# The softmax of three attention layers: the row maximum subtracted in PSUM by TensorE, the exponentials reading PSUM, and the first tile's turned probabilities copied by VectorE

## The chip, the cores and the metric

The kernel runs as one program on the 8 cores of one Trainium2 chip. Each core works on its own 4 of the 32 sequences and talks to no other core. The time is that of the slowest core, in device microseconds (us). The profile is that of core 1, the slowest of the profiled execution.

## The reference

Six layers follow one another, each closed by a residual and a layer norm. A is linear attention, B is causal cross attention, C is a mixture of two shared and four routed feed-forward experts, D is causal self attention with rotary positions, E is cross attention with a key mask and a relative position bias, and F is one feed-forward expert with a gate. There are 64 positions, 128 features and 16 heads of 8. The three softmax attentions (B, D and E) all compute this:

```
scores = q k^T (* 1/sqrt(8) in B and D) + mask (+ bias in E)
attn   = exp(scores - max(scores)) / sum(exp(scores - max(scores)))
out    = (attn v) Wo
x      = layernorm(x + out)
```

## The kernel before, in words

A core holds 256 tokens as T = 2 tiles of 128, where a tile is two sequences. The 16 heads are cut into HALVES = 2 halves of 8. So one attention layer has four units (tile, half), written (0,0), (0,1), (1,0) and (1,1), and each unit's scores fill one PSUM bank `ps_s[t][half]` of 128 x 512 fp32: 8 heads times 64 keys. All order is written by hand: every engine has its own instruction list, which it runs in that order, and semaphores join the lists.

In each attention layer TensorE first writes the mask into the banks and adds the scores on top (`scores`, line 399), for (0,0), (0,1), (1,0) and (1,1). After that comes `attention_body` (line 463). VectorE takes the maximum of each row (`maximum`, L904) and subtracts it on the way from PSUM to the SBUF tile `shifted` (`shift`, L911). ScalarE takes the exponential of `shifted` into `probs` (`exponentiate`, L698). TensorE turns `probs` with four 128 x 128 transposes per unit into `ps_t[half]` (`turn_probs`, L427), ScalarE copies the result to `probsT` (`take_probsT`, L703), and TensorE multiplies by the values with 16 small matmuls a tile (`attend`, L436). A column of ones beside the values gives the sums. Once both halves of a tile have been attended, VectorE takes the reciprocal of the sums and divides (`divide_heads`, L845 and L847), TensorE turns the heads (`turn_heads`, L443), ScalarE copies them (`take_headsT`), and TensorE adds the output projection to the residual (`open_out`, L447, and `project_out`, L451). Then come the layer norm and the next layer.

Since `ps_t` has one bank for each half, the turn of (1,half) may only overwrite it after the copy of (0,half). `keep_busy` (L292) are matmuls on zeros that fill waits. The lists of the two engines around the softmax are these:

```
VectorE: max(0,0) shift(0,0) max(0,1) shift(0,1) max(1,0) max(1,1) shift(1,0) shift(1,1)
ScalarE: exp(0,0) exp(0,1) copy(0,0) copy(0,1) exp(1,0) exp(1,1) copy(1,0) copy(1,1)
```

The feed-forward layers keep their hidden blocks `h` in the memory of `shifted`.

## Time and profile before

| | |
|---|---|
| three runs | 103.96, 104.04, 104.54 us; median 104.04 |
| the profiled execution, its time | 103.94 us |
| its span (first to last instruction, core 1) | 102.2 us |
| spans of the 8 cores | 98.1 to 102.2 us |
| busy: TensorE, VectorE, ScalarE, GpSimd | 85.1, 49.5, 46.2, 25.4 us |

An engine's busy time says little on its own, as each layer waits for other things. What is read below are three stretches of core 1: layer B from about 21 us, layer D from about 65 us and layer E from about 79 us. A record of a matmul shows its start and a modelled end; matmuls overlap, so the distance between two starts is the time that TensorE's queue needs for one. "x4" merges four records, and their time then runs from the first start to the last end. An fp32 matmul with 512 columns of scores shows as several records.

### The profile page before, as it was taken

The numbers are of one execution on the slowest core, as the hardware profiler recorded it, in microseconds if no ns is written. First come the engines' busy times: TensorE is split into PE (matmuls) and PEld (weight loads), VectorE is DVE, ScalarE is ACT, GpSimd is POOL, SyncE is SP. The second block draws the span as 40 slices with busy tenths as digits, with TensorE's granted clock in tenths as the row PEclk, the third lists the DMA queues.
The fourth block names the chain that finished last, engine by engine and source line by source line (L and its number), as shares of the span: only waits on it lengthen the run. The fifth ranks groups of instructions, "written<-read, shape, count | busy, mean of one in ns | idle before, by whom it ended". The sixth has DMA issues, their size and how long they took to land.

```text
span 102.2 us, 1931 instructions; the slowest of 8 cores (98.1 to 102.2 us)
## 1 busy us (share of the span) xinstructions
PE 85.1 (83%) x733; PEld 61.4 (60%) x733; DVE 49.5 (48%) x165; ACT 46.2 (45%) x109; POOL 25.4 (25%) x39
## 2 busy tenths in 40 slices
PE   6934099999899999999999998759999979979700
PEld 2513075333788889999999875228855348837600
DVE  0106409629826159212022659998251795441271
ACT  5006019734851875775554022658412258355200
POOL 7201037440002200180000213992031000034630
PEclk9995555999999999999999999999999999999996
DMA  2989999999000000000000000000000000000001
GB/s 47 116 108 293 319 338 329 343 278 235 36 0 6 0 0 0 3 6 0 0 0 0 0 0 0 6 0 0 0 6 0 0 0 0 0 6 0 0 0 55
DMA packets 2735, 6.46 MB, mean 63 GB/s; under 512 B 291, under 2 KB 1445, under 8 KB 2726
## 3 DMA queue, kind: packets, MB, share of 16 engines
q1 hardware_dynamic: 2582, 6.14, 22.5%
q10 hardware_dynamic: 144, 0.20, 0.6%
q8 instruction: 6, 0.10, 0.4%
q14 instruction: 3, 0.02, 0.1%
HBM read 6.21 MB, written 0.13 MB: 62 GB/s over the span
## 4 chain that ended last, share of the span: by engine, by line
PE 52%; DVE 22%; DMA 10%; POOL 5%; ACT 4%; issue 3%; SPq 2%; POOLq 1%
PE ps_s L529 10%; DMA pb<-in_pack_b 10%; PE ps_m L436 7%; PE ps_s L549 5%; DVE shifted L911 4%; DVE row_max L904 4%; PE ps_t L427 4%; PE ps_m L549 3%; POOL g_exp L1088 3%; PE ps_s L358 3%; DVE k_heads_D L897 3%; PE ps_s L292 2%; POOL rstd L1071 2%; DVE x_new L877 2%; PE ps_s L413 2%
## 5 line engine op out<-in xcount | busy, mean ns | idle before, releaser
L1071 POOL TENSOR_TENSOR rstd<-var_eps,minus_half 128x1 f32<-128x1 f32 x12 | 6.6, 552 | 45.8 <-DVE var_eps L858 31.2
L753 ACT ACTIVATE shifted<-ps_s,pc 128x256 f32<-128x256 f32 x28 | 13.0, 474 | 8.7 <-PE ps_s L529 8.7
L529 PE MATMUL ps_s<-xT,w_ff 128*128 128x256 f32 x56 | 15.9, 384 | 0.0
L904 DVE TENSOR_REDUCE row_max<-ps_s 128x8 f32<-128x512 f32 x12 | 8.0, 684 | 4.8 <-PE ps_s L413 4.7
L292 PE MATMUL ps_s<-nothing 128*128 128x512 bf16 x27 | 9.4, 449 | 0.9 <-POOL nothing L1124 0.9
L698 ACT ACTIVATE probs<-shifted 128x512 f32<-128x512 f32 x12 | 7.3, 630 | 4.9 <-DVE shifted L911 4.9
L529 PEld LDWEIGHTS ps_s<-xT,w_ff 128*128 128x128 f32 x56 | 8.8, 191 | 0.5 <-ACT shifted L753 0.3
L427 PE MATMUL ps_t<-pa,probs 128*128 128x128 f32 x48 | 7.3, 285 | 2.1 <-ACT probs L698 2.1
L427 PEld LDWEIGHTS ps_t<-pa,probs 128*128 128x128 f32 x48 | 5.0, 140 | 6.0 <-ACT probs L698 4.0
L911 DVE TENSOR_TENSOR shifted<-ps_s,row_max 128x512 f32<-128x512 f32 x12 | 8.0, 686 | 0.2
L549 PEld LDWEIGHTS ps_s<-w_ff,shifted 128*128 128x128 f32 x48 | 7.2, 191 | 0.6
L703 ACT COPY probsT<-ps_t 128x512 f32<-128x512 f32 x12 | 6.7, 585 | 1.5 <-PE ps_t L427 1.3
L549 PE MATMUL ps_s<-w_ff,shifted 128*128 128x128 f32 x48 | 7.3, 274 | 0.0
L413 PE MATMUL ps_s<-k_heads_B,qT 64*64 64x512 f32 x32 | 6.0, 608 | 0.0
L549 PEld LDWEIGHTS ps_m<-w_ff,shifted 128*128 128x128 f32 x32 | 4.8, 191 | 0.4
L1121 POOL TENSOR_TENSOR rel_lo<-probs,rel_hi 128x512 fp32r<-128x512 f32 x2 | 2.5, 1269 | 9.6 <-ACT rel_hi L673 9.6
L292 PEld LDWEIGHTS ps_s<-nothing 128*128 128x128 bf16 x27 | 2.9, 116 | 3.2 <-issue 1.6
L549 PE MATMUL ps_m<-w_ff,shifted 128*128 128x128 f32 x32 | 4.9, 274 | 0.0
L845 DVE RECIPROCAL den_inv<-ps_m 128x16 f32<-128x16 f32 x6 | 1.5, 258 | 6.5 <-PE ps_m L436 6.5
L327 PE MATMUL ps_s<-ctxT,pb 128*128 128x256 f32 x4 | 2.4, 707 | 2.6 <-DMA pb<-in_pack_b 2.6
L983 DVE SCALAR_TENSOR_TENSOR y_C<-ps_m,g_weights,y_C 128x128 f32<-128x128 f32 x4 | 1.2, 347 | 5.9 <-PE ps_m L549 5.9
L549 PEld LDWEIGHTS ps_t<-w_ff,shifted 128*128 128x128 f32 x32 | 3.9, 192 | 0.1
(166 smaller groups left out, 156.2 us busy)
## 6 DMA issues: line engine op xcount, KB each, us to landing
w_ff<-in_w_experts SPq DMA_DIRECT2D x7, 512.0 KB, 11.9
pc<-in_pack_c SPq DMA_DIRECT2D x1, 605.0 KB, 10.5
pb<-in_pack_b SPq DMA_DIRECT2D x1, 578.0 KB, 9.9
b<-in_b_rows SPq DMA_DIRECT2D x1, 448.0 KB, 15.3
pa<-in_pack_a ACTq DMA_DIRECT2D x1, 192.5 KB, 3.1
pa<-in_pack_a SPq DMA_DIRECT2D x1, 140.0 KB, 7.5
xT<-in_xT SPq DMA_DIRECT2D x1, 128.0 KB, 2.9
bkv<-in_bkv_lin SPq DMA_DIRECT2D x1, 128.0 KB, 6.2
```

Of the source, the lines that this page charges most:

```text
L292: pe.matmul(bank_[:], nothing[:].broadcast_to([P, P]), nothing[:].broadcast_to([P, 512]), start=True, stop=True)
L413: mm = pe.matmul(ps_s[t][half][batch(b), :], q[rows_, batch(b)], k_heads[lay.name][rows_, t * BT + b, :, :], start=False, stop=True, skip_ ...
L427: mm = pe.transpose(ps_t[half][:, i * P:(i + 1) * P], probs[:, t, first:first + 2, :], ident)
L436: mm = pe.matmul(ps_m[t][batch(b), i * 2 * HV:(i + 1) * 2 * HV], probsT[:, t, i, batch(b)], v_heads[lay.name][:, t * BT + b, i, :], start= ...
L529: pe.matmul(h_bank[j % 3][:, 0:N], w1(e, j % FB), xT[:, 1 + 3 * f, :], start=True, stop=True)\
L549: mm = pe.matmul(acc_bank[group][t][:, t * D:(t + 1) * D], h[:, k % RING, tok(t)], w2(e, j % FB), start=first and (t == 0 or group == NE), ...
L698: act.activation(probs[:, t, some, :], shifted[:, t, some, :], ACT.Exp, scale=HD**-0.5 if lay is not LAYER_E else 1.0).then_inc(s_exp, 1)
L703: act.copy(probsT[:, t, half * PAIRS:(half + 1) * PAIRS, :], ps_t[half][:])\
L753: act.activation(h[:, k % RING, :], h_bank[j % 3][:, 0:N], ACT.Relu if f == 0 else ACT.Gelu, bias=bias[:, j:j + 1]).then_inc(s_h, 1)
L904: dve.tensor_reduce(row_max[:, t, half * HH:(half + 1) * HH], ps_s[t][half][:].rearrange("p (h k) -> p h k", k=S), AX.X, ALU.max).then_inc ...
L911: dve.tensor_tensor(shifted[:, t, some, :], ps_s[t][half][:].rearrange("p (h k) -> p h k", k=S), row_max[:, t, some].unsqueeze(2).broadcas ...
L1071: pool.tensor_tensor(rstd[:, t, :], var_eps[:, t, :], minus_half[:], ALU.pow).then_inc(s_rstd, 1)
```

## The change

Three things change in `attention_body`, in all of the layers B, D and E.

- `shift` and the tile `shifted` are gone. In their place TensorE runs one more matmul per unit, `lower`: minus the identity (`minus_r`, fp32r, made once by GpSimd) times the row maxima, each repeated over its 64 keys, added to the scores in their bank. `row_max` is written as fp32r. The exponentials read the bank in PSUM and wait for `lower`. `h` has memory of its own.
- VectorE, not ScalarE, copies the turned probabilities of tile 0; ScalarE runs its four exponentials in a row.
- TensorE's list is written in another order: the four `lower` stand between the turns, both `keep_busy` of the body are gone, the turn of (1,0) comes ahead of the attends of tile 0, and the attends of tile 1 are split around `open_out(0)` and `turn_heads(0)`.

```diff
@@ -121,6 +121,7 @@
 
         id16 = sb("id16", [P, P], BF16)
         ident_r = sb("ident_r", [P, P], F32R)
+        minus_r = sb("minus_r", [P, P], F32R)
         causal = sb("causal", [P, S], BF16)
         select = sb("select", [BT, P], BF16)
         key_neg = sb("key_neg", [BT, T, S], BF16)
@@ -145,8 +146,7 @@
         rotating = sb("rotating", [P, 2, T, 2, P])
         straight, turned = rotating[:, 0], rotating[:, 1]
         qkT = sb("qkT", [P, T, 2, P])
-        row_max = sb("row_max", [P, T, H])
-        shifted = sb("shifted", [P, T, H, S])
+        row_max = sb("row_max", [P, T, H], F32R)
         probs = sb("probs", [P, T, H, S])
 
         rel = probs[:, 1]
@@ -167,7 +167,7 @@
         xT_bias = sb("xT_bias", [P, N])
 
 
-        h = shifted[:].rearrange("p t h s -> p (t h s)")[:, 0:RING * N].rearrange("p (r n) -> p r n", r=RING)
+        h = sb("h", [P, RING, N])
         g_max, g_sum, g_inv = (sb(n, [P, T]) for n in ("g_max", "g_sum", "g_inv"))
         g_shifted, g_exp, g_probs = (sb(n, [P, T, NR]) for n in ("g_shifted", "g_exp", "g_probs"))
         g_equal = sb("g_equal", [P, T, NE, NE])
...
@@ -337,7 +337,7 @@
                     at = k * H
                     if at % 512 == 0:
 
-                        pe.wait_ge(s_shifted, LAYER_B.unit(at // 512, 1 - at // 512))
+                        pe.wait_ge(s_exp, LAYER_B.unit(at // 512, 1 - at // 512))
                     for b in range(BT):
                         mm = pe.matmul(rel_bank[at // 512][batch(b), at % 512:at % 512 + KEYS * H],
                                        W("buckets")[:, S - 1 - k:2 * S - 1 - k], W("rel_bias"), start=True, stop=True)
@@ -415,6 +415,13 @@
                                    skip_group_check=True)
                 mm.then_inc(s_scores, 1)
 
+            def lower(lay, t, half):
+
+                pe.wait_ge(s_max, lay.unit(t, half))
+                pe.matmul(ps_s[t][half][:].rearrange("p (h k) -> p h k", k=S), minus_r[:],
+                          row_max[:, t, half * HH:(half + 1) * HH].unsqueeze(2).broadcast_to([P, HH, S]),
+                          start=False, stop=True, skip_group_check=True).then_inc(s_lowered, 1)
+
             def turn_probs(lay, t, half):
 
                 pe.wait_ge(s_exp, lay.unit(t, half))
@@ -464,20 +471,22 @@
 
 
                 n = lay.norm + 1
+                lower(lay, 0, 0)
+                lower(lay, 0, 1)
                 turn_probs(lay, 0, 0)
-                keep_busy(ps_s[0][0], 1)
+                lower(lay, 1, 0)
                 turn_probs(lay, 0, 1)
-                keep_busy(ps_s[0][0], 1)
+                lower(lay, 1, 1)
+                turn_probs(lay, 1, 0)
                 attend(lay, 0, 0)
                 attend(lay, 0, 1)
-                turn_probs(lay, 1, 0)
                 turn_probs(lay, 1, 1)
+                attend(lay, 1, 0)
+                open_out(lay, 0)
                 turn_heads(lay, 0)
-                attend(lay, 1, 0)
                 attend(lay, 1, 1)
-                open_out(lay, 0)
+                open_out(lay, 1)
                 project_out(lay, 0)
-                open_out(lay, 1)
                 turn_heads(lay, 1)
                 if following:
                     mask(following, 0, 0)
@@ -576,6 +585,7 @@
             project(LAYER_B, 0)
             turn_x(0, 1)
 
+            pe.wait_ge(s_minus_r, 1)
             pe.wait_ge(s_vBE, 2 * T)
             pe.wait_ge(s_kT, 2)
             masks(LAYER_B, 1)
@@ -694,8 +704,8 @@
 
             def exponentiate(lay, t, half):
                 some = slice(half * HH, (half + 1) * HH)
-                act.wait_ge(s_shifted, lay.unit(t, half))
-                act.activation(probs[:, t, some, :], shifted[:, t, some, :], ACT.Exp,
+                act.wait_ge(s_lowered, lay.unit(t, half))
+                act.activation(probs[:, t, some, :], ps_s[t][half][:].rearrange("p (h k) -> p h k", k=S), ACT.Exp,
                                scale=HD**-0.5 if lay is not LAYER_E else 1.0).then_inc(s_exp, 1)
 
             def take_probsT(lay, t, half):
@@ -716,8 +726,6 @@
             def attention_body(lay, following=None):
                 exponentiate(lay, 0, 0)
                 exponentiate(lay, 0, 1)
-                take_probsT(lay, 0, 0)
-                take_probsT(lay, 0, 1)
                 exponentiate(lay, 1, 0)
                 exponentiate(lay, 1, 1)
                 take_probsT(lay, 1, 0)
@@ -904,23 +912,18 @@
                 dve.tensor_reduce(row_max[:, t, half * HH:(half + 1) * HH],
                                   ps_s[t][half][:].rearrange("p (h k) -> p h k", k=S), AX.X, ALU.max).then_inc(s_max, 1)
 
-            def shift(lay, t, half):
-
-                dve.wait_ge(s_max, lay.unit(t, half))
-                some = slice(half * HH, (half + 1) * HH)
-                dve.tensor_tensor(shifted[:, t, some, :], ps_s[t][half][:].rearrange("p (h k) -> p h k", k=S),
-                                  row_max[:, t, some].unsqueeze(2).broadcast_to([P, HH, S]), ALU.subtract)\
-                    .then_inc(s_shifted, 1)
+            def take_probsT(lay, t, half):
+                dve.wait_ge(s_turned, lay.unit(t, half))
+                dve.tensor_copy(probsT[:, t, half * PAIRS:(half + 1) * PAIRS, :],
+                                ps_t[half][:].rearrange("p (i n) -> p i n", n=P)).then_inc(s_probsT[half], 1)
 
             def attention_body(lay):
                 maximum(lay, 0, 0)
-                shift(lay, 0, 0)
                 maximum(lay, 0, 1)
-                shift(lay, 0, 1)
                 maximum(lay, 1, 0)
                 maximum(lay, 1, 1)
-                shift(lay, 1, 0)
-                shift(lay, 1, 1)
+                take_probsT(lay, 0, 0)
+                take_probsT(lay, 0, 1)
                 n = lay.norm + 1
                 y = [ps_t[t][:, 0:D] for t in range(T)]
                 divide_heads(0, lay)
@@ -1074,6 +1077,7 @@
 
                 pool.wait_ge(s_pa, 16)
                 pool.tensor_copy(id16[:], ident)
+                pool.tensor_scalar(minus_r[:], ident, -1.0, None, ALU.mult).then_inc(s_minus_r, 1)
                 pool.wait_ge(s_pb, 16)
                 pool.tensor_copy(causal[:], W("causal")).then_inc(s_const, 1)
                 pool.tensor_copy(ident_r[:], ident)
```

TensorE's list in layer E, before: from the last scores to `project_out(0)` and `open_out(1)` (L427 turns probabilities, L436 attends, L443 turns heads, L292 is the filler).

```order
L413 MATMUL ps_s<-k_heads_B,qT 64x512 x6
L427 MATMUL ps_t<-pa,probs 128x128 x4
L292 MATMUL ps_s<-nothing 128x512
L427 MATMUL ps_t<-pa,probs 128x128 x4
L292 MATMUL ps_s<-nothing 128x512
L436 MATMUL ps_m<-v_heads_E,probsT 64x18 x16
L427 MATMUL ps_t<-pa,probs 128x128 x8
L443 MATMUL ps_m<-pa,heads 128x128
L436 MATMUL ps_m<-v_heads_E,probsT 64x18 x16
L447 MATMUL ps_t<-pa,xT 128x128
L451 MATMUL ps_t<-pc,headsT 128x128
L447 MATMUL ps_t<-pa,xT 128x128
```

TensorE's list at the same place in the changed kernel (L421 is `lower`, L434 turns probabilities, L443 attends, L454 is `open_out`, L450 turns heads).

```order
L413 MATMUL ps_s<-k_heads_B,qT 64x512 x6
L421 MATMUL ps_s<-row_max,minus_r 128x512 x2
L434 MATMUL ps_t<-pa,probs 128x128 x4
L421 MATMUL ps_s<-row_max,minus_r 128x512
L434 MATMUL ps_t<-pa,probs 128x128 x4
L421 MATMUL ps_s<-row_max,minus_r 128x512
L434 MATMUL ps_t<-pa,probs 128x128 x4
L443 MATMUL ps_m<-v_heads_E,probsT 64x18 x16
L434 MATMUL ps_t<-pa,probs 128x128 x4
L443 MATMUL ps_m<-v_heads_E,probsT 64x18 x8
L454 MATMUL ps_t<-pa,xT 128x128
L450 MATMUL ps_m<-pa,heads 128x128
```

Two `lower` stand right behind all of the scores, and the third and fourth behind one group of turns each; B and D have the same rows. VectorE's list in layer E, before:

```order
L904 TENSOR_REDUCE row_max<-ps_s 128x8
L911 TENSOR_TENSOR shifted<-ps_s,row_max 128x512
L904 TENSOR_REDUCE row_max<-ps_s 128x8
L911 TENSOR_TENSOR shifted<-ps_s,row_max 128x512
L904 TENSOR_REDUCE row_max<-ps_s 128x8 x2
L911 TENSOR_TENSOR shifted<-ps_s,row_max 128x512 x2
L845 RECIPROCAL den_inv<-ps_m 128x16
```

VectorE's list at the same place in the changed kernel (L912 is the maximum, L917 the copy of the turned probabilities):

```order
L912 TENSOR_REDUCE row_max<-ps_s 128x8 x4
L917 COPY probsT<-ps_t 128x512 x2
L853 RECIPROCAL den_inv<-ps_m 128x16
L855 TENSOR_TENSOR heads<-ps_m,den_inv 128x128
L853 RECIPROCAL den_inv<-ps_m 128x16
```

The four maxima now follow each other, the four subtractions are gone, and two copies stand between the maxima and the reciprocal.

## Rows read from the trace of the kernel before

**Rows 1.** the page: first line, part 1 (busy), part 4 (chain by line)

```profile
span 102.2 us, 1931 instructions; the slowest of 8 cores (98.1 to 102.2 us)
...
PE 85.1 (83%) x733; PEld 61.4 (60%) x733; DVE 49.5 (48%) x165; ACT 46.2 (45%) x109; POOL 25.4 (25%) x39
...
PE ps_s L529 10%; DMA pb<-in_pack_b 10%; PE ps_m L436 7%; PE ps_s L549 5%; DVE shifted L911 4%; DVE row_max L904 4%; PE ps_t L427 4%; PE ps_m L549 3%; POOL g_exp L1088 3%; PE ps_s L358 3%; DVE k_heads_D L897 3%; PE ps_s L292 2%; POOL rstd L1071 2%; DVE x_new L877 2%; PE ps_s L413 2%
```

**Rows 2.** chain of waits that ended last, layer E: start, us, what

```profile
88.61 0.15 PE ps_m L443
```

**Rows 3.** timeline of layer E, all engines; in brackets the idle time before

```profile
79.82 0.69 DVE L904 TENSOR_REDUCE row_max<-ps_s 128x8 f32<-128x512 f32 x1 [2.48 <-PE ps_s L413]
...
81.27 0.63 ACT L698 ACTIVATE probs<-shifted 128x512 f32<-128x512 f32 x1 [0.78 <-DVE shifted L911]
...
81.98 0.66 PE L427 MATMUL ps_t<-pa,probs 128*128 128x128 f32 x4
...
84.07 0.59 ACT L703 COPY probsT<-ps_t 128x512 f32<-128x512 f32 x1 [0.27 <-PE ps_t L427]
...
84.18 1.18 PE L436 MATMUL ps_m<-v_heads_E,probsT 128*64 128x18 f32 x32
...
85.28 1.14 PE L427 MATMUL ps_t<-pa,probs 128*128 128x128 f32 x8
...
86.61 1.14 PE L436 MATMUL ps_m<-v_heads_E,probsT 128*64 128x18 f32 x32
...
87.68 0.49 PE L447 MATMUL ps_t<-pa,xT 128*128 128x128 f32 x2
...
88.00 0.39 PE L451 MATMUL ps_t<-pc,headsT 128*128 128x128 f32 x2
...
88.45 0.31 PE L443 MATMUL ps_m<-pa,heads 128*128 128x128 f32 x1
```

**Rows 4.** timeline of layer B: first exponential, last scores, second turn of heads

```profile
23.76 0.63 ACT L698 ACTIVATE probs<-shifted 128x512 f32<-128x512 f32 x1 [0.68 <-DVE shifted L911]
...
23.95 0.60 PE L413 MATMUL ps_s<-k_heads_B,qT 64*64 64x512 f32 x2
...
30.94 0.31 PE L443 MATMUL ps_m<-pa,heads 128*128 128x128 f32 x1
```

**Rows 5.** timeline of layer D: first maximum, last scores, exponential, turn

```profile
65.36 0.68 DVE L904 TENSOR_REDUCE row_max<-ps_s 128x8 f32<-128x512 f32 x1
...
66.31 0.59 PE L413 MATMUL ps_s<-k_heads_D,qkT 64*64 64x512 f32 x1
...
66.86 0.63 ACT L698 ACTIVATE probs<-shifted 128x512 f32<-128x512 f32 x1 [1.20 <-DVE shifted L911]
...
73.88 0.32 PE L443 MATMUL ps_m<-pa,heads 128*128 128x128 f32 x1
```

**Rows 6.** timeline of TensorE, layer E: start, us, engine, line, operation, tiles, count

```profile
79.18 0.60 PE L413 MATMUL ps_s<-k_heads_B,qT 64*64 64x512 f32 x2
79.70 0.38 PE L371 MATMUL ps_m<-xT,pc 128*128 128x128 f32 x1
...
81.46 0.59 PE L413 MATMUL ps_s<-k_heads_B,qT 64*64 64x512 f32 x2
...
87.53 0.22 PE L436 MATMUL ps_m<-v_heads_E,probsT 128*64 128x18 f32 x2
```

**Rows 7.** timeline of TensorE between D and E: fp32r, and what follows

```profile
74.44 0.50 PE L358 MATMUL ps_s<-rel_hi,ident_r 128*128 128x512 f32 x1
74.78 0.39 PE L358 MATMUL ps_s<-rel_lo,ident_r 128*128 128x512 f32 x1
75.01 0.27 PE L451 MATMUL ps_t<-pc,headsT 128*128 128x128 f32 x1
```

**Rows 8.** instructions that write exp_q: ns min/median/max, starts, form

```profile
L635 ACT ACTIVATE exp_q<-ps_m,pa x1: 454/454/454, 8.8 to 8.8; 128x256 f32<-128x256 f32 x1
```

**Rows 9.** windows: busy time by engine in layer D, clock granted, DMA

```profile
64.90:67.74 2.84, 1.47 (x9) 0.48 (x9) 2.77 (x7) 1.35 (x4) 2.84 (x3) 1.00 0.00 0
```

More of the change, by code:

```diff
@@ L193, in build @@
         s_b2_in = sem("s_b2_in")
-        s_nothing, s_zeros, s_warm, s_minus_half, s_const, s_base_e = names(
-            "nothing", "zeros", "warm", "minus_half", "const", "base_e")
+        s_nothing, s_zeros, s_warm, s_minus_r, s_minus_half, s_const, s_base_e = names(
+            "nothing", "zeros", "warm", "minus_r", "minus_half", "const", "base_e")
         s_rel_mm, s_rel, s_rel_hi, s_rel_lo = names("rel_mm", "rel", "rel_hi", "rel_lo")
@@ L205, in build @@
         s_rope_mul = [sem(f"s_rope_mul{t}") for t in range(T)]
-        s_proj, s_q, s_scores, s_max, s_shifted, s_exp, s_turned = names(
-            "proj", "q", "scores", "max", "shifted", "exp", "turned")
+        s_proj, s_q, s_scores, s_max, s_lowered, s_exp, s_turned = names(
+            "proj", "q", "scores", "max", "lowered", "exp", "turned")
         s_probsT = [sem(f"s_probsT_half{half}") for half in range(HALVES)]
```

## The prediction, made before the changed kernel had run

> **What bounds the kernel now.** The page first: of a span of 102.2 us TensorE is busy for 85.1, VectorE for 49.5 and ScalarE for 46.2, and in the chain that ended last the subtraction (L911) and the maximum (L904) on VectorE hold 4% each [rows 1]. That makes VectorE look like the bound of the softmax. But a share of the chain says what the time was spent on, not what comes back when it goes, so I read the timeline of each attention layer. The chain passes through the second turn of heads, `turn_heads(1)` [rows 2]. What comes after it (projection, layer norm, next scores) keeps its order and its parts, so a layer costs what the start of that instruction moves by. The before-times to compare with:
>
> - E: first exponential at 81.27, `turn_heads(1)` at 88.45, that is 7.18 later [rows 3].
> - B: 23.76 and 30.94, again 7.18 [rows 4].
> - D: 66.86 and 73.88, that is 7.02 [rows 5].
>
> So I split the question for each layer: by how much does the first exponential move, and how long is it from there to `turn_heads(1)`?
>
> **The first exponential.** Before, it needs the maximum and the subtraction of unit (0,0) alone. Now it needs `lower(0,0)`, and that stands in TensorE's list behind all the scores, those of tile 1 included. The maximum of (0,0) ends at 79.82 + 0.69 = 80.51 in E [rows 3], while TensorE starts its last pass of scores only at 81.46 [rows 6]. From the start of a last pass to a full-array matmul behind it TensorE takes 0.52 (79.18 to 79.70 [rows 6]). So `lower(0,0)` starts at 81.98, 1.4 us after its maximum is there.
>
> No trace of before shows `lower`: 512 columns of fp32r, one value repeated 64 times. The nearest are the fp32r matmuls of the bias, also 512 columns: the first, whose weights come just ahead of it, takes 0.50 to its end and 0.34 to the next; the second 0.39 and 0.23 [rows 7]. The ends are 0.39 and 0.50. I take 0.50 for `lower(0,0)` (first behind the scores) and 0.45 for `lower(1,0)`. Were the repeated fp32r values read in two passes as fp32 is, a scores pass of 512 columns prices that at about 0.9; that is a rival below. PSUM to the next engine takes 0.04 (79.18 + 0.60 to 79.82 [rows 3, 6]).
>
> E: 81.98 + 0.50 + 0.04 = 82.52 against 81.27, **1.25 later**. B has the same geometry: last pass at 23.95, so 23.95 + 0.52 + 0.54 = 25.01 against 23.76, **1.25 later**. In D VectorE is late with building the keys and the first maximum starts at 65.36, ends 66.04; the last pass starts at 66.31 [rows 5]. The two halves run side by side there, so the way to the next matmul lies between 0 and 0.52; I take 0.32. 66.31 + 0.32 + 0.54 = 67.17 against 66.86, **0.31 later**.
>
> **From there to the second turn of heads.** An exponential from PSUM of this size isn't in the trace. From SBUF it takes 0.63, the copy of the same 128 x 512 from PSUM 0.59 [rows 3]. An exponential of 256 from PSUM with a bias column took 0.454 [rows 8]; with 0.59/512 for each further element, 0.75 is an outer bound. It is nearest to the copy: 0.60, ends 0.59 and 0.75. The Trainium skill (VectorE: DVE Perf Modes, the TRN2 errata) puts ScalarE 52 of its cycles, 43 ns, lower from PSUM than from SBUF; by that page 0.63 becomes 0.59 and the sum of this case some 0.06 less.
>
> In E, all on the path:
>
> - exp(0,0) 82.52 to 83.12, and 0.08 to TensorE (81.27 + 0.63 to 81.98 [rows 3]): the turn of (0,0) starts at 83.20. A group of four turns takes 0.49 of the queue (eight end 0.48 later than four, 1.14 against 0.66 [rows 3]).
> - `lower(1,0)` at 83.69, end 84.14, exp(1,0) 84.18 to 84.78, turn(1,0) at 84.86. Between lie exp(0,1) from 83.03 (exponentials overlap a little), the turn of (0,1) from about 84.0 and `lower(1,1)` from about 84.5; they fit, with about 0.1 to spare.
> - From 84.86 TensorE doesn't wait: turn(1,0) 0.49, both attends of tile 0 1.10 (84.18 to 85.28), turn(1,1) 0.49, attend(1,0) 0.58, `open_out(0)` 0.32 (87.68 to 88.00), turn of heads 0.12, attend(1,1) 0.66 to its end. An attend of one half is half of the starts, 86.61 to 87.53, less the switch, 0.44, plus 0.14 to the next instruction (87.53 to 87.68) or 0.22 to its end [rows 3, 6]. Sum 3.76: the end is at 88.62.
> - reciprocal, division and waits as before: 86.61 + 1.14 = 87.75 to 88.45 is 0.70 [rows 3]. `turn_heads(1)` at 89.32.
>
> From the first exponential that is 6.80 where it was 7.18: **0.38 saved** in E and B, and 7.02 - 6.80 = **0.22 saved** in D.
>
> What is hidden. VectorE's copies, priced at 0.69 as its read of the same 512 from PSUM (79.82 [rows 3]), run at 83.90 to 84.59 and 84.71 to 85.40; turn(1,0) wants the first at 84.86, attend(0,1) the second at about 85.9. Without that cover, each 0.1 of copy beyond costs 0.1. The three last maxima run while TensorE does scores. ScalarE's copy of (1,1) ends about 0.1 before attend(1,1) wants it: the thinnest cover. GpSimd makes `minus_r` while it would wait for the second weight pack. `h` in its own memory moves nothing, as nothing waited for `shifted`. Queued behind the waiting `lower(0,0)` is all of TensorE's layer, so its delay passes to both other engines.
>
> **Sum.** B 1.25 - 0.38 = +0.87, D 0.31 - 0.22 = +0.09, E +0.87: **+1.8 us**. Against the profiled execution's 103.94 that is 105.8, and that execution lies 0.10 under the median 104.04, so 105.8 to 105.9; I say 105.8. The VectorE gain is real (12 subtractions of about 0.69 leave it), but 6 of the 12 had stood on the path, and two `lower`, each with an exponential behind it, stand there now, the first of them held back by scores that it doesn't need.
>
> **Rivals.**
>
> - *Faster.* The chain read as a budget: were `lower(0,0)` able to go right after its maximum, the first exponential in E would start at 80.51 + 0.05 + 0.54 = 81.10 (0.05 for the way to TensorE, between the 0.04 and 0.08 of the others), 0.17 earlier, and with the 0.38 a layer would gain 0.55; D: 66.04 + 0.59 = 66.63, 0.23 earlier, gain 0.45. Sum -1.55, 102.4 us. For it speaks VectorE's 4% [rows 1]; against it stands the order of the list. It decides if the exponential in B and E comes less than about 0.4 late. Chance 7%.
> - *No change.* Low ends everywhere (`lower` 0.39 twice, 0.59 for the exponential twice, nothing between D's last pass and `lower`) give 1.8 - 3 x 0.19 - 0.32 = +0.9, so it would also need TensorE to save another 0.4 or more in its three stretches of 3.76. Chance 6%.
> - *The clock.* The fillers are gone. The Trainium skill (TensorE: Matmul & The Clock Gate, HAM oscillation) warns of a stream of matmuls with gaps falling to the slow clock. The trace has such a place: D from 64.90 to 67.74, TensorE busy 1.47 of 2.84 us, and the clock stayed at full, 2.4 GHz, 1.00 [rows 9]. The new gaps (one of about 0.6 a layer, 82.6 to 83.2) are smaller. At 1.2 GHz through one layer its 3.76 doubles, so about 109.6 us. Chance 3%.
> - *`lower` in two passes*, 0.9 for 0.48 on two of them a layer: +2.5, 108.3 us. Chance 3%.
>
> **Numbers.** The forecast case, slower by 0.9 to 2.8 us, has 81%. Its low end is the +0.9 above; its high end has 0.75 for the exponentials, 6 x 0.15 = 0.9 more: 106.7. With 0.2 for the spread of the runs the range is 104.8 to 106.9, and the 19% of rivals are left out. A measurement of this kernel tells 0.5%, 0.52 us, from no change. Faster 7%, same 6%, slower 87%.
>
> **What would show it.** In the profile of the changed kernel: `lower(0,0)` within 0.1 of the last scores pass plus 0.52, its maximum done over 1 us before in B and E; exponentials near 0.60 each; TensorE without a wait from turn(1,0) to attend(1,1); `turn_heads(1)` 0.9 later in B and E against the same layer's first scores, and 0.1 in D; clock at 1.00 throughout. The prediction is wrong if scores of tile 1 don't hold `lower(0,0)`, if the copy to `probsT` by VectorE takes over 1 us, or if `lower` costs unlike a bias matmul.

## The result: 2% slower, and the profile after

The changed kernel takes 106.29 us (median of 4 runs, 105.94 to 106.77) against 104.18 us for the kernel before on the same chip: a ratio of 1.0219, 95% interval 1.0185 to 1.0252. The forecast was 105.8 us in a range of 104.8 to 106.9. Here and below a ratio leaves out the executions in the slow state, in which cores ran at a lower granted clock, and a median is that of all executions, so the two needn't agree where a kernel has many such executions. The profiled execution's span is 104.1 us on core 1, where that of before was 102.2 [rows 1].

The page of the changed kernel, its first lines and the granted clock:

```profile
span 104.1 us, 1932 instructions; the slowest of 8 cores (100.7 to 104.1 us)
...
PE 87.9 (84%) x739; PEld 62.6 (60%) x739; DVE 45.9 (44%) x159; ACT 43.5 (42%) x103; POOL 26.0 (25%) x40
...
PEclk9999755999999999999999999999999999999975
```

TensorE is busy for 2.8 us more, VectorE for 3.6 less. The clock stands at full, 2.4 GHz, from the 8th slice almost to the end. The next rows are the timeline of layer E, to be read against [rows 3].

```profile
79.70 1.07 PE L413 MATMUL ps_s<-k_heads_B,qT 64*64 64x512 f32 x4
...
80.82 0.69 DVE L912 TENSOR_REDUCE row_max<-ps_s 128x8 fp32r<-128x512 f32 x1 [2.47 <-PE ps_s L413]
...
82.99 0.70 PE L421 MATMUL ps_s<-row_max,minus_r 128*128 128x512 f32 x2
83.51 1.09 ACT L708 ACTIVATE probs<-ps_s 128x512 f32<-128x512 f32 x2 [2.01 <-PE ps_s L421]
...
84.16 0.66 PE L434 MATMUL ps_t<-pa,probs 128*128 128x128 f32 x4 [0.47 <-ACT probs L708]
...
84.57 0.46 PE L421 MATMUL ps_s<-row_max,minus_r 128*128 128x512 f32 x1
...
84.86 1.35 DVE L917 COPY probsT<-ps_t 128x512 f32<-128x512 f32 x2 [0.72 <-PE ps_t L434]
...
85.07 1.25 ACT L708 ACTIVATE probs<-ps_s 128x512 f32<-128x512 f32 x2 [0.48 <-PE ps_s L421]
...
85.72 0.66 PE L434 MATMUL ps_t<-pa,probs 128*128 128x128 f32 x4
...
86.31 1.11 PE L443 MATMUL ps_m<-v_heads_E,probsT 128*64 128x18 f32 x32
...
88.52 0.49 PE L454 MATMUL ps_t<-pa,xT 128*128 128x128 f32 x2
...
89.04 0.65 PE L443 MATMUL ps_m<-v_heads_E,probsT 128*64 128x18 f32 x16
...
90.37 0.33 PE L450 MATMUL ps_m<-pa,heads 128*128 128x128 f32 x1
```

Layer E's scores now begin at 79.70, where before they began at 78.70. From there the first exponential comes after 3.81 us (before 81.27 - 78.70 = 2.57), and `turn_heads(1)` after 10.67 (before 9.75). `lower(0,0)` starts at 82.99, 1.5 us after its maximum has ended (80.82 + 0.69), right behind the scores, as forecast. The exponentials that read PSUM take 0.60 (two in 1.09, so they start 0.49 apart).

The same reading on all eight cores, in each layer from the first matmul of its scores to three later starts, median of the cores whose clock stayed at full in that layer (us, worked out from the starts in the traces; the last column is the sum of the three layers' ways to `turn_heads(1)` less that of before):

| kernel | first exponential B, D, E | first attend B, D, E | `turn_heads(1)` B, D, E | sum |
|---|---|---|---|---|
| before | 2.58, 3.64, 2.58 | 5.48, 6.39, 5.49 | 9.76, 10.66, 9.76 | 0 |
| changed | 3.81, 4.03, 3.81 | 6.61, 6.83, 6.61 | 10.68, 10.90, 10.68 | +2.08 |
| early_lower | 2.95, 4.03, 2.95 | 6.56, 6.83, 6.56 | 10.63, 10.89, 10.62 | +1.96 |
| lower_twice | 4.02, 4.32, 4.02 | 7.04, 7.34, 7.04 | 11.10, 11.40, 11.10 | +3.42 |
| after_old_order | 3.81, 4.10, 3.81 | 5.92, 6.21, 5.92 | 10.30, 10.60, 10.30 | +1.02 |
| early_old_order | 2.95, 4.03, 2.95 | 5.91, 6.14, 5.91 | 10.25, 10.52, 10.25 | +0.84 |
| copies_on_act | 3.81, 4.03, 3.81 | 7.53, 7.75, 7.53 | 11.60, 11.82, 11.60 | +4.84 |
| before_no_filler | 2.57, 3.58, 2.57 | 5.27, 6.14, 5.27 | 9.76, 10.61, 9.76 | -0.05 |
| one_lower | 2.57, 3.64, 2.57 | 5.05, 6.02, 5.05 | 9.54, 10.51, 9.54 | -0.59 |
| one_lower_mixed | 2.57, 3.58, 2.57 | 5.05, 5.96, 5.05 | 9.57, 10.47, 9.56 | -0.58 |
| one_lower_filled | 2.57, 3.53, 2.57 | 5.05, 5.91, 5.05 | 9.70, 10.55, 9.69 | -0.24 |

Where the attends are split between other work, the first attend is that of (0,0). Between the layers nothing moves: from `turn_heads(1)` of B to the scores of D it is 32.28 before and 32.29 after, from D to E 4.81 and 4.83, and from E's to the end 13.71 both times. So the whole loss lies in the three stretches, +0.92, +0.24 and +0.92, and its sum of 2.08 fits the measured difference of 2.1.

The figure for D needs care. In D the cores of one execution fall into two groups: `turn_heads(1)` comes after 10.55 or 10.66 before, and after 10.90 or 11.06 in the changed kernel. More cores of before are in the late group and more of the changed kernel in the early one, so the medians compare unlike cores. Like with like, D loses 0.35 or 0.40, and the sum is 2.2; the ratio's interval allows 1.9 to 2.6. The same holds for the other rows: their D, and so their sum, is uncertain by up to 0.16. Why there are two groups wasn't found.

### The profile page after: what moved, and what is told of

Same layout as the page of the kernel before. It is cut to its first block, busy times and chain, and to the rows that moved or that the text cites. A ratio compares the mean times of both kernels' runs of the same rounds, so it can differ in the third digit from the quotient of the medians.

```text
span 104.1 us, 1932 instructions; the slowest of 8 cores (100.7 to 104.1 us)
## 1 busy us (share of the span) xinstructions
PE 87.9 (84%) x739; PEld 62.6 (60%) x739; DVE 45.9 (44%) x159; ACT 43.5 (42%) x103; POOL 26.0 (25%) x40
## 3 DMA queue, kind: packets, MB, share of 16 engines
q1 hardware_dynamic: 2582, 6.14, 22.1%
HBM read 6.21 MB, written 0.13 MB: 61 GB/s over the span
## 4 chain that ended last, share of the span: by engine, by line
PE 66%; DVE 11%; DMA 9%; POOL 4%; issue 2%; ACT 2%; SPq 2%; POOLq 1%; ACTq 0%
PE ps_s L538 10%; DMA pb<-in_pack_b 9%; PE ps_s L413 7%; PE ps_t L434 7%; PE ps_m L443 6%; PE ps_s L558 5%; PE ps_m L558 3%; PE ps_s L292 3%; POOL g_exp L1092 3%; PE ps_s L358 3%; DVE k_heads_D L905 3%; PE ps_s L421 2%; PE ps_s L327 2%; PE ps_s L330 2%; PE ps_t L454 2%
## 5 line engine op out<-in xcount | busy, mean ns | idle before, releaser
L761 ACT ACTIVATE h<-ps_s,pc 128x256 f32<-128x256 f32 x28 | 13.0, 476 | 8.6 <-PE ps_s L538 8.6
L912 DVE TENSOR_REDUCE row_max<-ps_s 128x8 fp32r<-128x512 f32 x12 | 7.7, 685 | 6.3 <-PE ps_s L413 6.2
L708 ACT ACTIVATE probs<-ps_s 128x512 f32<-128x512 f32 x12 | 6.8, 597 | 7.3 <-PE ps_s L421 7.1
L434 PE MATMUL ps_t<-pa,probs 128*128 128x128 f32 x48 | 7.7, 282 | 1.6 <-ACT probs L708 1.5
L292 PE MATMUL ps_s<-nothing 128*128 128x512 bf16 x21 | 7.4, 483 | 0.9 <-POOL nothing L1128 0.9
L558 PEld LDWEIGHTS ps_s<-w_ff,h 128*128 128x128 f32 x48 | 7.2, 191 | 0.6
L434 PEld LDWEIGHTS ps_t<-pa,probs 128*128 128x128 f32 x48 | 5.3, 140 | 3.9 <-ACT probs L708 3.7
L558 PE MATMUL ps_s<-w_ff,h 128*128 128x128 f32 x48 | 7.3, 274 | 0.0
L558 PEld LDWEIGHTS ps_m<-w_ff,h 128*128 128x128 f32 x32 | 4.8, 191 | 0.4
L917 DVE COPY probsT<-ps_t 128x512 f32<-128x512 f32 x6 | 4.0, 692 | 2.2 <-PE ps_t L434 2.2
L421 PE MATMUL ps_s<-row_max,minus_r 128*128 128x512 f32 x12 | 4.9, 447 | 0.0
L558 PE MATMUL ps_m<-w_ff,h 128*128 128x128 f32 x32 | 4.9, 274 | 0.0
L292 PEld LDWEIGHTS ps_s<-nothing 128*128 128x128 bf16 x21 | 2.4, 124 | 3.4 <-issue 1.9
L558 PEld LDWEIGHTS ps_t<-w_ff,h 128*128 128x128 f32 x32 | 3.9, 192 | 0.1
```

Source lines behind the costliest of these rows:

```text
L292: pe.matmul(bank_[:], nothing[:].broadcast_to([P, P]), nothing[:].broadcast_to([P, 512]), start=True, stop=True)
L421: pe.matmul(ps_s[t][half][:].rearrange("p (h k) -> p h k", k=S), minus_r[:], row_max[:, t, half * HH:(half + 1) * HH].unsqueeze(2).broadca ...
L434: mm = pe.transpose(ps_t[half][:, i * P:(i + 1) * P], probs[:, t, first:first + 2, :], ident)
L558: mm = pe.matmul(acc_bank[group][t][:, t * D:(t + 1) * D], h[:, k % RING, tok(t)], w2(e, j % FB), start=first and (t == 0 or group == NE), ...
L708: act.activation(probs[:, t, some, :], ps_s[t][half][:].rearrange("p (h k) -> p h k", k=S), ACT.Exp, scale=HD**-0.5 if lay is not LAYER_E ...
L761: act.activation(h[:, k % RING, :], h_bank[j % 3][:, 0:N], ACT.Relu if f == 0 else ACT.Gelu, bias=bias[:, j:j + 1]).then_inc(s_h, 1)
```

## The experiments

Each was measured beside the kernel before (median 103.99 to 104.03 us in the three sets). In copies_on_act, before_no_filler and before_new_order most or all executions had cores at the low clock, so their medians and ratios are read as "well above", not as a size; the sizes come from the layers that ran at full clock.

**early_lower**: is it the scores of tile 1 ahead of `lower(0,0)`?

```diff
+            lower(LAYER_B, 0, 0)
             for half in range(HALVES):
                 scores(LAYER_B, 1, half)
...
+                    lower(following, 0, 0)
                     for half in range(HALVES):
                         scores(following, 1, half)
...
-                lower(lay, 0, 0)
+                if lay is LAYER_D:
+                    lower(lay, 0, 0)
```

> The changed kernel with lower(0,0) ahead of tile 1's scores in B and E (D as it is). Queue theory: what costs is that the first exponential starts 1.24 us late in B and E, because lower(0,0) stands behind tile 1's scores. Then the first exponential comes about 0.85 us earlier in each of the two and the time falls by about 1.7, to 104.6 us. Work theory: TensorE bounds the layer and four lower add about 1.2 us of its time; the first exponential comes as much earlier, but the scores of tile 1, the other lower and the turns end when they did, so turn_heads(1) moves by under 0.2 a layer and the time stays at about 106.1 us.

Measured: 106.21 us, ratio 1.0203 (1.0177 to 1.0229). The first exponential does come 0.86 earlier in B and E, and the layer gains 0.05. The timeline of its layer E (core 6, scores from 79.96) shows why:

```profile
79.96 1.08 PE L413 MATMUL ps_s<-k_heads_B,qT 64*64 64x512 f32 x4
...
82.39 0.48 PE L421 MATMUL ps_s<-row_max,minus_r 128*128 128x512 f32 x1
...
82.81 1.09 PE L413 MATMUL ps_s<-k_heads_B,qT 64*64 64x512 f32 x8
82.91 0.60 ACT L711 ACTIVATE probs<-ps_s 128x512 f32<-128x512 f32 x1 [1.15 <-PE ps_s L421]
...
83.82 0.48 PE L421 MATMUL ps_s<-row_max,minus_r 128*128 128x512 f32 x1
...
84.14 0.60 PE L434 MATMUL ps_t<-pa,probs 128*128 128x128 f32 x4
84.34 0.60 ACT L711 ACTIVATE probs<-ps_s 128x512 f32<-128x512 f32 x1 [0.83 <-PE ps_s L421]
...
85.96 0.63 PE L434 MATMUL ps_t<-pa,probs 128*128 128x128 f32 x4
...
90.59 0.33 PE L450 MATMUL ps_m<-pa,heads 128*128 128x128 f32 x1
```

The scores of tile 1, which had been under way since shortly after (0,1), now wait for `lower(0,0)`, and so does `lower(0,1)` behind them (82.81 to 83.82). The second exponential starts 84.34 - 79.96 = 4.38 after the scores' begin, while in the changed kernel it was 83.51 + 0.49 - 79.70 = 4.30. The turn of (0,0) stands behind `lower(0,1)` in the list, so it starts 4.18 after the scores' begin where it was 4.46, and the turn of (1,0) at 6.00 where it was 6.02: the gain of the first exponential is not handed on. The queue theory falls in this form: the first exponential's lateness is visible, but taking it away moves the end by 0.05 only.

**lower_twice**: what does one `lower` cost on the path?

```diff
-                pe.matmul(ps_s[t][half][:].rearrange("p (h k) -> p h k", k=S), minus_r[:],
-                          row_max[:, t, half * HH:(half + 1) * HH].unsqueeze(2).broadcast_to([P, HH, S]),
-                          start=False, stop=True, skip_group_check=True).then_inc(s_lowered, 1)
+                for _ in range(2):
+                    mm = pe.matmul(ps_s[t][half][:].rearrange("p (h k) -> p h k", k=S), minus_r[:],
+                                   row_max[:, t, half * HH:(half + 1) * HH].unsqueeze(2).broadcast_to([P, HH, S]),
+                                   start=False, stop=True, skip_group_check=True)
+                mm.then_inc(s_lowered, 1)
...
-                pool.tensor_scalar(minus_r[:], ident, -1.0, None, ALU.mult).then_inc(s_minus_r, 1)
+                pool.tensor_scalar(minus_r[:], ident, -0.5, None, ALU.mult).then_inc(s_minus_r, 1)
```

> The changed kernel with each lower as two matmuls by minus one half of the identity, so twelve more of the same kind. Queue theory: only lower(0,0) and lower(1,0) lie on the path, at 0.23 to 0.34 us each: +0.6 a layer, about +1.7, 108.0 us. Work theory, with TensorE without a gap: all four count, +1.2 a layer, about +3.4, 109.7 us.

Measured: 107.63 us, ratio 1.0328 (1.0295 to 1.0361), +1.3 over the changed kernel; the layers say +1.34. Per layer it is 0.42, 0.50 and 0.42 by the medians, and 0.42 in D too with like cores compared: two times 0.21, the distance between `lower` that follow each other with the same weights (four end 0.43 later than two, 1.13 against 0.70). Its layer E (core 6, scores from 80.43):

```profile
83.72 1.13 PE L422 MATMUL ps_s<-row_max,minus_r 128*128 128x512 f32 x4
84.46 1.09 ACT L710 ACTIVATE probs<-ps_s 128x512 f32<-128x512 f32 x2 [2.23 <-PE ps_s L422]
...
87.47 1.11 PE L445 MATMUL ps_m<-v_heads_E,probsT 128*64 128x18 f32 x32
```

The first exponential comes 4.03 after the scores' begin, 0.22 later than in the changed kernel, and the first attend 7.04, 0.43 later. So one `lower` lies ahead of the first exponential and one more between it and the first attend: two a layer on the path, as the queue theory and the walk of the prediction had it. The full work theory, all four, asked for more than twice that.

**after_old_order**: the changed kernel with TensorE's order of before around the attends.

```diff
                 lower(lay, 1, 1)
-                turn_probs(lay, 1, 0)
                 attend(lay, 0, 0)
                 attend(lay, 0, 1)
+                turn_probs(lay, 1, 0)
                 turn_probs(lay, 1, 1)
-                attend(lay, 1, 0)
-                open_out(lay, 0)
                 turn_heads(lay, 0)
+                attend(lay, 1, 0)
                 attend(lay, 1, 1)
-                open_out(lay, 1)
+                open_out(lay, 0)
                 project_out(lay, 0)
+                open_out(lay, 1)
```

> The changed kernel with the attends of tile 0 ahead of both turns of tile 1 and open_out behind the attends again, as before; the lower stay where the change has them. If the new order of TensorE's list is part of the loss, attend(0,0) starts when turn(1,0) does now, open_out(0) (0.32 us) leaves the path, and two short waits for copies come back: about -0.3 a layer, -0.9, 105.4 us. If the new order was a gain that hides part of the loss, this is slower than 106.3, by up to the 0.3 a layer that it was credited with: 107.2 us.

Measured: 105.14 us, ratio 1.0102 (1.0076 to 1.0127), 1.1 us under the changed kernel: about half of the loss is the new order. It costs 0.38 in B and E, and in D too with like cores compared (10.90 to 10.52, 11.06 to 10.68). Its layer E (core 4, scores from 79.15):

```profile
79.15 1.08 PE L413 MATMUL ps_s<-k_heads_B,qT 64*64 64x512 f32 x4
...
85.07 1.28 PE L443 MATMUL ps_m<-v_heads_E,probsT 128*64 128x18 f32 x32
...
86.28 1.09 PE L434 MATMUL ps_t<-pa,probs 128*128 128x128 f32 x8
...
87.61 1.14 PE L443 MATMUL ps_m<-v_heads_E,probsT 128*64 128x18 f32 x32
...
88.68 0.49 PE L454 MATMUL ps_t<-pa,xT 128*128 128x128 f32 x2
...
89.45 0.31 PE L450 MATMUL ps_m<-pa,heads 128*128 128x128 f32 x1
```

`turn_heads(1)` comes 10.30 after the first scores instead of 10.67. The attend of tile 1 ends at 88.75 and `open_out(0)` (88.68) lies behind it, in the time in which VectorE divides and TensorE would wait. In the changed kernel it lay ahead, at 88.52 before the attend at 89.04, for 0.32 us, and 0.23 us of idle time stood ahead of the last turn instead.

**early_old_order**: both of these edits together.

> The changed kernel with lower(0,0) ahead of tile 1's scores in B and E and with TensorE's order of before behind it. If an early first exponential is worth nothing because the scores of tile 1, and with them the maximum of (1,0), move back by one lower, the time is that of after_old_order, 105.1 us. If it was only the new order that wasted the 0.86 us, attend(0,0) starts up to 0.4 sooner in B and E and the time falls by 0.4 to 0.8, to 104.5 us.

Measured: 105.11 us, ratio 1.0095 (1.0068 to 1.0122), the same as after_old_order. An early first exponential is worth 0.05 a layer in B and E in this order too (10.25 against 10.30). That speaks against the queue theory a second time.

**copies_on_act**: the copies of tile 0 back on ScalarE.

```diff
                 exponentiate(lay, 0, 1)
+                take_probsT(lay, 0, 0)
+                take_probsT(lay, 0, 1)
                 exponentiate(lay, 1, 0)
...
                 maximum(lay, 1, 1)
-                take_probsT(lay, 0, 0)
-                take_probsT(lay, 0, 1)
```

> The changed kernel with ScalarE copying tile 0's turned probabilities between its exponentials, as before. If VectorE's copies carry the saving behind the first exponential, exp(1,0) now starts behind two copies, about 1.0 us later, and turn(1,0) with it: up to +1.0 a layer, about +2.5, 108.8 us. If they don't matter the time stays at 106.3 us.

Measured: 111.55 us, ratio 1.0525 (1.0464 to 1.0586), and single executions up to 123.5. The layers at full clock come to +2.76 over the changed kernel, 0.92 a layer; what a time has above that comes with cores at the low clock. Core 3 of its profiled execution (the windows' columns as in [rows 9]):

```profile
66.00:74.00 8.00, 6.15 (x64) 3.89 (x62) 3.65 (x9) 5.00 (x12) 5.23 (x4) 1.00 0.01 2
74.00:90.00 16.00, 16.00 (x73) 9.07 (x74) 3.61 (x12) 2.38 (x7) 1.12 (x2) 0.51 0.00 1
90.00:106.00 16.00, 14.99 (x105) 10.05 (x98) 3.32 (x8) 4.71 (x10) 0.00 (x0) 0.50 0.00 1
```

**copies_on_act_filled**: the same with three fillers before turn(1,0).

```diff
                 lower(lay, 1, 1)
+                keep_busy(ps_s[0][0], 3)
                 turn_probs(lay, 1, 0)
```

> copies_on_act with three fillers before turn(1,0), in the wait of about 1 us that its trace shows there. If its 111.6 us were part real wait and part low clock, the clock now stays at full, the layers show 11.60, 11.82 and 11.60 us as its undisturbed cores did (2.76 more than the changed kernel's), and the time is 109.0 us. If the wait alone made it, the time stays above 111.

Measured: 108.93 us (108.78 to 109.21), ratio 1.0473 (1.0447 to 1.0499). The layers are the same to 0.01 us, and none of the six executions shows the low clock any more. So in the new order VectorE's copies save 2.6 us (2.76 by the layers), and without them and without fillers the kernel also lost its clock in five of seven executions. What the copies save in the old order, in which the attends of tile 0 stand ahead of the turn of (1,0), no run shows.

**before_no_filler**: the kernel before without the two `keep_busy` of the body.

> The kernel before without the two fillers of each attention body. If the fillers only fill waits, the time stays at 104.0 us and the granted clock in the attention layers at 1.00: the first attends may start up to 0.2 earlier, but their second half waits for the copy of (0,1) as before. If the missing fillers are part of the change's loss through the clock, a layer shows the level of 1.2 GHz and the time rises by over 2 us.

Measured: 112.1 us, ratio 1.065 (1.0598 to 1.0703). All seven executions lie above 110 us, while none of the kernel before does. At full clock the layers are the same (9.76 in B and E; the -0.05 in the table is D's mix of cores); but in the profiled execution one core lost the clock in layer B and three in layer E. Core 5, where layer B's scores start at 20.98: its longest wait in B, and its windows (the columns as in [rows 9]):

```profile
25.66 0.66 PE L427 MATMUL ps_t<-pa,probs 128*128 128x128 f32 x4 [0.74 <-ACT probs L696]
...
20.00:27.00 7.00, 6.17 (x50) 2.99 (x49) 4.82 (x8) 3.27 (x8) 1.21 (x2) 1.00 0.75 234
27.00:38.00 11.00, 11.00 (x129) 9.59 (x131) 3.33 (x13) 3.83 (x8) 1.11 (x2) 0.53 0.01 1
38.00:56.00 18.00, 17.99 (x127) 16.67 (x126) 6.30 (x27) 11.53 (x26) 2.54 (x2) 1.00 0.00 1
```

In the first window TensorE was busy 6.17 of 7.00 us at 2.4 GHz, and most of what it was idle is one wait of 0.74 us, in which the kernel before has a filler. The next eleven microseconds ran at nearly 1.2 GHz (0.53), and layer B took 11.87 instead of 9.76. With the two fillers of 0.22 us a layer this didn't happen.

**before_new_order**: the kernel before with TensorE's new order, in which the fillers are gone too; no `lower`, and VectorE and ScalarE as before. The edit goes on with the order of the second half.

```diff
-                keep_busy(ps_s[0][0], 1)
                 turn_probs(lay, 0, 1)
-                keep_busy(ps_s[0][0], 1)
+                turn_probs(lay, 1, 0)
                 attend(lay, 0, 0)
                 attend(lay, 0, 1)
-                turn_probs(lay, 1, 0)
                 turn_probs(lay, 1, 1)
...
```

> The kernel before (VectorE subtracts, ScalarE copies) with TensorE's new order alone, without lower. In the trace of before exp(1,0) ends at 85.18 in E, so turn(1,0) starts at 85.26; in the changed kernel turn_heads(1) came 4.65 later (85.72 to 90.37). That gives 89.91 against 88.45, +1.46 a layer, about +4.4, 108.4 us: the order then pays only together with exponentials that don't wait for copies. If the order is neutral or a gain by itself, the time is at or below 104.0 us.

Measured: 127.47 us, ratio 1.2162 (1.2088 to 1.2235). The one layer B at full clock (core 2, scores from 18.50) took 11.19, +1.43 where +1.46 was worked out. With that much in each layer the time would be 108.4 us; what lies above comes with the clock, as all eight cores ran D and E at the low level for some time. The waits and the end of core 2's layer B, and the page's clock row:

```profile
23.18 0.66 PE L427 MATMUL ps_t<-pa,probs 128*128 128x128 f32 x4 [0.73 <-ACT probs L696]
25.04 0.66 PE L427 MATMUL ps_t<-pa,probs 128*128 128x128 f32 x4 [1.20 <-ACT probs L696]
...
29.70 0.33 PE L443 MATMUL ps_m<-pa,heads 128*128 128x128 f32 x1
...
PEclk9999999965579999999999985555555555555586
```

This layer also gives the price of `lower` by itself. copies_on_act differs from this kernel by it alone: the order is the same, ScalarE copies, there are no fillers, and four `lower` stand in place of the four subtractions. Its B took 11.60, so that exchange costs 0.41. And the parts don't simply add up: the new order costs 1.43 while ScalarE copies, as the turn of (1,0) and all behind it then wait for a late exponential, and 0.38 once VectorE does.

**one_lower**: `lower` for unit (0,1) alone, where TensorE waits anyway; VectorE subtracts the other three, ScalarE copies, no fillers. `minus_r` and the wait of that unit's exponential for `lower` are as in the changed kernel, the rest as before; the edit is shown in part.

```diff
                 maximum(lay, 0, 1)
-                shift(lay, 0, 1)
                 maximum(lay, 1, 0)
...
+                lower(lay, 0, 1)
                 turn_probs(lay, 0, 0)
-                keep_busy(ps_s[0][0], 1)
                 turn_probs(lay, 0, 1)
-                keep_busy(ps_s[0][0], 1)
```

> The kernel before with lower for unit (0,1) alone, where TensorE is idle before the first turn, and no fillers; VectorE subtracts the other three and is 0.7 us sooner with tile 1. If the change's loss is TensorE's time for lower on the path, one lower in an idle place costs nothing and exp(1,0) comes about 0.15 earlier: -0.45, 103.5 us. If what costs is lower as such (its wait, its place in PSUM), this is slower than 104.0 too.

Measured: 103.75 us, ratio 0.9969 (0.9946 to 0.9992): the only kernel faster than before with an interval clear of 1, by 0.3%. One of its 12 executions took 113.3 us with two cores at a granted clock of about 0.8. Its layer E (core 7, scores from 78.40):

```profile
78.40 1.08 PE L415 MATMUL ps_s<-k_heads_B,qT 64*64 64x512 f32 x4
...
80.98 0.63 ACT L712 ACTIVATE probs<-shifted 128x512 f32<-128x512 f32 x1 [0.78 <-DVE shifted L925]
...
81.70 0.48 PE L423 MATMUL ps_s<-row_max,minus_r 128*128 128x512 f32 x1
...
82.22 0.60 ACT L712 ACTIVATE probs<-ps_s 128x512 f32<-128x512 f32 x1 [0.61 <-PE ps_s L423]
...
83.45 1.39 PE L445 MATMUL ps_m<-v_heads_E,probsT 128*64 128x18 f32 x32
...
87.94 0.31 PE L452 MATMUL ps_m<-pa,heads 128*128 128x128 f32 x1
```

The second exponential starts at 82.22, 3.82 after the scores' begin, where before it was 3.99 (2.57 and the 1.42 between the two, 23.76 to 25.18 in layer B); `turn_heads(1)` comes 9.54 after it. That is 0.22 less than in before_no_filler, which has no fillers either. The layers save 0.59, the time 0.28: in this kernel, and in the two that follow, the time of an execution lies 2.1 to 2.3 us above its slowest core's span, against 1.7 to 1.9 in the others. What those 0.3 us outside the span are wasn't found.

**one_lower_mixed** and **one_lower_filled**: tile 1's units interleaved on all three engines, and one filler between the attends of tile 0.

> As one_lower, but exp(1,0) ahead of the copy of (0,1) on ScalarE, maximum and subtraction unit by unit for tile 1, and TensorE in the order attend(0,0), turn(1,0), attend(0,1), turn(1,1), attend(1,0), turn of heads, attend(1,1). By the walk through layer E, turn(1,0) starts at about 84.4 and attend(1,1) ends about 0.3 sooner than before: -0.9, 103.1 us. If TensorE's wait for the copies of tile 1 takes it back, 103.5 to 104.0 us.

> one_lower with one filler matmul between attend(0,0) and attend(0,1), where TensorE waits for the copy of (0,1) about 0.2 us. If the filler only covers a wait, the layers keep their 9.54, 10.51 and 9.54 us and the time stays at one_lower's 103.7, 0.3 under the kernel before, without any run at the low clock. If one_lower's saving came from the missing fillers, it is lost: 104.0 us.

Measured: 103.86 us (0.9984, 0.9961 to 1.0006) and 104.22 us (1.0017, 0.9993 to 1.004). In the mixed order the turn of (1,0) starts 5.63 after the scores' begin, 0.75 sooner than in one_lower, and the layer still ends where one_lower's ends. The expectation put that down to waits for copies. The trace (core 6, scores from 78.42) shows no such wait: from the first attend to the last TensorE goes from group to group, each group of turns or half of attends taking 0.57 to 0.59, where four turns in a row behind others take 0.48. The filler costs 0.15 a layer (in D too, with like cores compared): the attends of (0,1) start 0.90 behind those of (0,0) instead of 0.75, so it didn't fit into the wait. One of the 12 executions with it still took 110.7 us.

## Why the prediction was right, and which of its steps were not

- *`lower(0,0)` behind all the scores.* Right, with its 0.52 and its size: the first exponential came 1.23 us later in B and E where 1.25 stood. In D it was 0.39 by the medians and 0.55 on core 1, where 0.31 stood. The way from the last pass of scores to the next full-array matmul had been taken as 0.32, between 0 and 0.52; it was 0.52 there as well. Core 1, layer D of the changed kernel:

```profile
66.90 0.59 PE L413 MATMUL ps_s<-k_heads_D,qkT 64*64 64x512 f32 x1
67.42 0.48 PE L421 MATMUL ps_s<-row_max,minus_r 128*128 128x512 f32 x1
```

- *Exponential from PSUM 0.60, VectorE's copies hidden, GpSimd's `minus_r` hidden.* Right: 0.60; copies two in 1.35 without anyone waiting; the stretches outside the layers didn't move.
- *From the first exponential to the second turn of heads, 6.80.* It was 6.87. The saving was 0.31 where 0.38 stood (in D 0.15 of 0.22). Two errors lie in it, and they offset each other in part. From the turn of (1,0) to the end of attend(1,1) TensorE doesn't wait, as said, but takes 3.97 (from 85.72 to 89.04 + 0.65) where 3.76 stood: a group of four turns ahead of attends holds the queue for 0.59, not 0.49 (85.72 to 86.31), and the turn of heads for 0.20, not 0.12. Ahead of that, from the first exponential to the turn of (1,0), it is 2.21 where 2.34 stood.
- *The sum.* +1.83 forecast, +2.08 in the layers by the medians, 2.2 with like cores compared: 0.87 became 0.92 twice, and D's 0.09 became 0.24, or 0.35 to 0.40 with like cores. D is the mis-sized term, by its 0.32 that was 0.52.
- *What the loss hangs on.* This failed. The rival "faster" was said to be decided by how late the first exponential comes. early_lower and early_old_order took 0.86 us of that lateness away and got 0.05 back. The walk had nearly the right numbers for the list as it stands, but its split into "late start" and "saving behind it" isn't a split of causes: put the first `lower` earlier, and the scores of tile 1 and the other `lower` move back, and the second exponential comes no sooner. So that the total came out says little for this reason. By these two runs the rival's sum, an earlier first exponential plus the full 0.38, would not have come to 102.4 us either.
- *The order.* It was never priced alone; the 0.38 was credited to order and copies together. Apart, the order costs 0.38 a layer with VectorE's copies (after_old_order) and 1.43 without them (before_new_order), and it is VectorE's copies that save, 0.92 a layer in the new order.
- *The clock.* Right for this kernel: 1.00 in the layers. But the reason was thin. One stretch at 1.00 with gaps [rows 9] was read as room; before_no_filler shows that the room is nearly used up, and a rival with 3% would have been true of a kernel that differs by two fillers. The Trainium skill (TensorE: Matmul & The Clock Gate, A second HAM failure mode) tells of a kernel that falls to the low level through frequent short idle times between its groups of matmuls. The traces here bear that out in part only: the longest waits behind the scores of layer B were 0.74 us in before_no_filler, 0.47 and 0.96 in copies_on_act, 0.73 and 1.20 in before_new_order, against 0.52 before and 0.47 in the changed kernel. But in layer D the kernel before waits for 0.53, 0.84 and 0.22 us and stays at 1.00, so the length of one wait doesn't decide it, and what does stays open. That the `lower`, which stand where the fillers stood, are what kept the changed kernel's clock up is argued from this and from one_lower, which has one `lower` and no fillers and was slowed in one of 12 executions where before_no_filler was in seven of seven; no run took them away alone.

What follows of the causes: of the 0.92 us in B and E, 0.38 are the new order (10.68 to 10.30) and 0.54 are left with `lower` in four units and the copies on VectorE. How those two share it in the old order isn't shown, as no run there has one without the other; in the new order the exchange of the subtractions for `lower` costs 0.41. The 0.54 can be followed to two places: the second exponential starts at 4.30 instead of 3.99, as its `lower` waits for scores and for the other `lower`, +0.31; and from there to the first attend it takes 1.62 (4.30 to 5.92) where it took 1.49 with the fillers (3.99 to 5.48), +0.13. The last 0.10 lie between the first attend and `turn_heads(1)` (4.38 against 4.28); they weren't traced further.

## What to carry to other kernels

Work moved from an engine with slack to the engine that the stage waits for is paid in full wherever it lies between two dependent steps; it is free only in a place where that engine already waits. Here one of four subtractions had such a place, and that version gained 0.3%, while all four, with the copies moved, lost 1% in the old order and 2% in the new. When an item in an in-order list is late, ask what moves back if it is put first, before calling its lateness the cost. And time each part of an edit alone, and with the others: this one held a gain in its own order (copies on VectorE), a loss (four `lower`) and another loss whose size hangs on the gain (the order).

## What the runs showed of the hardware

- Two 128 x 512 matmuls on zeros in each of three layers, 0.22 us of the queue each, decide between 104.0 and about 112 us here: without them (before_no_filler) TensorE's granted clock fell to the 1.2 GHz level on some cores for 7 to 10 us, in one case after a stretch in which it was busy for 6.17 of 7.00 us.
- A second fp32r matmul of 512 columns behind a first with the same weights costs 0.21 us (lower_twice), with each value repeated 64 times by a stride of zero. That isn't slower than the bias matmul without repeats, 0.23 to the next [rows 7].
- An exponential of 128 x 512 takes 0.60 us from PSUM and 0.63 from SBUF.
- From the start of the last 64 x 64 pass of scores to a matmul on the whole array behind it TensorE takes 0.52 us, in E (79.18 to 79.70 [rows 6]) as in D (66.90 to 67.42).
- Four turns hold TensorE's queue for 0.48 us ahead of other turns [rows 3] and for 0.59 ahead of attends (85.72 to 86.31).
